# Keys and scores in one ring of three PSUM banks, three banks for projections, one attended sum kept back behind each score

## What was changed

Projections get three banks of their own, used in turn. Keys of a unit and the scores share a ring of three banks; a unit's keys take two places in it, one for each user pair of a quad (`v`), and keys and activations go in the order of `v`. A place is free once the activations (or the maximum) of the place three before it are done. VectorE does the last of the four attended sums of a unit with a score one stage later, behind the reciprocal.

```diff
-RING_BANKS = 4
+HIST_BANKS = 3
+RING_BANKS = 3
 def ring_order():
     for unit in range(UNITS):
-        yield "quad", 2 * unit
-        yield "quad", 2 * unit + 1
-        if unit in SCORED_IN:
-            yield "score", SCORED_IN[unit]
-    yield "score", LAST - 1
+        yield "keys", 2 * unit
+        yield "keys", 2 * unit + 1
+        if unit + KEY_LAG in SCORED_IN:
+            yield "score", SCORED_IN[unit + KEY_LAG]
+        if unit == UNITS - 2:
+            yield "score", LAST - 1
     yield "score", LAST
...
+        hist_ps = psum("hist_ps", [128, HIST_BANKS, 512])
         ring_ps = psum("ring_ps", [128, RING_BANKS, 512])
-        key_ps = psum("key_ps", [128, 2, 512])
...
# ScalarE, relu
-                for at in range(2):
-                    g = 2 * unit + at
-                    for v in range(2):
-                        act.activation(hidden[:, g % HID_SLOTS, v, :], banks[:, v, at * SEQ:(at + 1) * SEQ], ACT.Relu,
-                                       bias=query[:, 2 * g + v:2 * g + v + 1]).then_inc(relu_done, 1)
+                for v in range(2):
+                    for at in range(2):
+                        g = 2 * unit + at
+                        act.activation(hidden[:, g % HID_SLOTS, v, :], ring_bank("keys", 2 * unit + v)[:, at * SEQ:(at + 1) * SEQ],
+                                       ACT.Relu, bias=query[:, 2 * g + v:2 * g + v + 1]).then_inc(relu_done, 1)
...
# TensorE, project
-                    wait_bank("quad", g)
+                    wait(pe, masked_summed, 2 * (g - HIST_BANKS + 1))
...
# TensorE, wait_bank: what a place of the ring waits for
-                    if before == "quad":
-                        pe.wait_ge(masked_summed, 2 * (m + 1))
+                    if left == "keys":
+                        pe.wait_ge(relu_done, 2 * (m + 1))
                     else:
                         pe.wait_ge(max_ready, m + 1)
...
# TensorE, keys
                 pe.wait_ge(masked_summed, 4 * (unit + 1))
-                if unit < UNITS - 1:
-                    wait(pe, relu_done, 4 * unit)
-                banks = key_banks(unit)
-                for j in range(2):
+                for v in range(2):
+                    wait_bank("keys", 2 * unit + v)
+                for v in range(2):
                     for h in range(2):
-                        product = pe.matmul(banks[64 * j:64 * j + 64, h ^ j, 0:QCOLS], key_weights(h),
-                                            kept[64 * h:64 * h + 64, first:first + 2, h ^ j, :], start=True, stop=True)
+                        j = h ^ v
+                        product = pe.matmul(ring_bank("keys", 2 * unit + v)[64 * j:64 * j + 64, 0:QCOLS], key_weights(h),
+                                            kept[64 * h:64 * h + 64, first:first + 2, v, :], start=True, stop=True)
...
# VectorE, the loop over units
                     invert(SCORED_IN[unit - 1])
+                if unit - 1 in SCORED_IN and unit > DELAY:
+                    attended_sum(unit - DELAY - 1, (3,))
                 masked_sum(2 * unit)
                 if unit >= DELAY:
-                    attended_sum(unit - DELAY)
+                    attended_sum(unit - DELAY, (0, 1, 2) if unit in SCORED_IN else range(UNIT_PAIRS))
```

More of the change, by code:

```diff
@@ L148, in ring_bank @@
             return ring_ps[:, RING_AT[kind, n] % RING_BANKS, :]
-        z1_banks = RING_AT["quad", QUADS - 2] % RING_BANKS
-        z1 = ring_ps[:, z1_banks:z1_banks + 2, 0:HALF]
+        z1_at = RING_AT["keys", 2 * UNITS - 2] % RING_BANKS
+        z1 = ring_ps[:, z1_at:z1_at + 2, 0:HALF]
         z2, z3, z4 = (bank.rearrange("p (h n) -> p h n", h=2)
-                      for bank in (ring_bank("score", LAST - 1)[0:HID2], ring_bank("score", LAST - 1)[0:HID3],
-                                   ring_bank("score", LAST)[0:1]))
+                      for bank in (hist_ps[0:HID2, 2, :], hist_ps[0:HID3, 2, :], ring_bank("score", LAST)[0:1, :]))
         def superblock(unit):
@@ L160, in attn_banks @@
         def attn_banks(unit):
-            return key_ps if unit > FREE_AT and (unit - FREE_AT) % 2 == 1 else attn_ps
-        def key_banks(unit):
-            return ring_ps[:, z1_banks:z1_banks + 2, :] if unit == UNITS - 1 else key_ps
+            return hist_ps if unit > FREE_AT and (unit - FREE_AT) % 2 == 1 else attn_ps
         warmup_cleared = sem("warmup_cleared")
@@ L379, in _ @@
             act.wait_ge(cand_product, 1)
-            act.activation(cand[:, :], key_ps[:, 0, 0:HALF], ACT.Identity, bias=param("bi")).then_inc(cand_ready, 1)
+            act.activation(cand[:, :], ring_ps[:, 0, 0:HALF], ACT.Identity, bias=param("bi")).then_inc(cand_ready, 1)
             act.wait_ge(query_ready, 1)
@@ L402, in keep_busy @@
             def keep_busy():
-                pe.matmul(key_ps[:, 1, 0:QCOLS], warmup[:, 0:128], warmup[:, :], start=True, stop=True)
+                pe.matmul(ring_ps[:, 1, 0:QCOLS], warmup[:, 0:128], warmup[:, :], start=True, stop=True)
             def queries():
@@ L418, in queries @@
                 for h in range(2):
-                    product = pe.matmul(key_ps[64 * h:64 * h + 64, 0, 0:HALF], param("wi"),
+                    product = pe.matmul(ring_ps[64 * h:64 * h + 64, 0, 0:HALF], param("wi"),
                                         candT[:, h, :, :].rearrange("f g v -> f (g v)"), start=True, stop=True)
@@ L425, in whole_project @@
                 for h in range(2):
-                    product = pe.matmul(ring_bank("quad", g)[64 * h:64 * h + 64, 0:QCOLS], param("wi"),
+                    product = pe.matmul(hist_ps[64 * h:64 * h + 64, g, 0:QCOLS], param("wi"),
                                         history[:, 0, h, 2 * g:2 * g + 2, :].rearrange("f p s -> f (p s)"),
@@ L429, in whole_project @@
                 product.then_inc(hist_ready, 1)
[L431 to L434, removed]
-                    if before == "quad":
-                        pe.wait_ge(masked_summed, 2 * (m + 1))
-                    else:
-                        pe.wait_ge(max_ready, m + 1)
             def half_project(g, half):
@@ L443, in half_project @@
                 for h in range(2):
-                    product = pe.matmul(ring_bank("quad", g)[64 * h:64 * h + 64, 0:QCOLS], param("wi", rows),
+                    product = pe.matmul(hist_ps[64 * h:64 * h + 64, g % HIST_BANKS, 0:QCOLS], param("wi", rows),
                                         history[rows, unit % LOAD_SLOTS, h, 2 * at:2 * at + 2, :].rearrange("f p s -> f (p s)"),
@@ L460, in project, with wait_bank @@
                     half_project(g - 1, 1)
+            def wait_bank(kind, n):
+                at = RING_AT[kind, n] - RING_BANKS
+                if at >= 0:
+                    left, m = RING[at]
+                    if left == "keys":
+                        pe.wait_ge(relu_done, 2 * (m + 1))
+                    else:
+                        pe.wait_ge(max_ready, m + 1)
             def keys(unit):
@@ L494, in spread_attn @@
                 if unit == FREE_AT + 1:
-                    pe.wait_ge(relu_done, 4 * (UNITS - 1))
+                    pe.wait_ge(masked_summed, 2 * QUADS)
                 else:
@@ L530, in mlp_stage @@
                 if stage == 2:
-                    pe.wait_ge(max_ready, SUPERBLOCKS - 1)
                     pe.wait_ge(x1_ready, n + 1)
@@ L609, in masked_sum @@
                     dve.scalar_tensor_tensor(out=kept[:, g % KEPT_SLOTS, u, :], in0=item[:, :], scalar=pair_len[:, col:col + 1],
-                                             in1=ring_bank("quad", g)[:, u * SEQ:(u + 1) * SEQ], op0=ALU.is_lt, op1=ALU.mult,
+                                             in1=hist_ps[:, g % HIST_BANKS, u * SEQ:(u + 1) * SEQ], op0=ALU.is_lt, op1=ALU.mult,
                                              accum_out=hist_sum[:, col:col + 1]).then_inc(masked_summed, 1)
```

## The computation

```python
cand = candidate_features @ Wi + bi
hist = history_features @ Wi + bi
qh = cand @ Wq
kh = hist @ Wk
hidden = jax.nn.relu(qh[:, None, :] + kh)
scores = hidden @ Wv
scores = jnp.where(mask, scores, -1000000000.0)
attn = jax.nn.softmax(scores, axis=1)
interest = jnp.einsum('bs,bse->be', attn, hist)
avg = jnp.sum(hist * mask[:, :, None], axis=1) / lens
x = jnp.concatenate([interest, cand, avg], axis=1)
...
```

## The kernel as it stood

| | |
|---|---|
| time, median of 3 runs | 210.62 us (210.37 to 210.71) |
| the profiled execution | 210.84 us, its span 208.8 us |
| TensorE (PE) busy | 198.3 us, 95% |
| VectorE (DVE) busy | 175.7 us, 84% |
| ScalarE (ACT) busy | 105.9 us, 51% |
| GpSimd (POOL) busy | 68.8 us, 33% |
| granted TensorE clock, mean | 0.983 of full |

### Profiler output for the unedited kernel

How to read it: one execution, slowest core, us unless ns; L and a number is a source line. 1 busy time by engine, 2 the same in 40 slices (tenths; PEclk the granted TensorE clock), 3 DMA queues, 4 the chain that set the end, 5 groups by cost and what they waited for, 6 DMA issues and landing times.

```text
span 208.8 us, 7333 instructions
## 1 busy us (share of the span) xinstructions
PE 198.3 (95%) x2628; PEld 91.5 (44%) x2628; DVE 175.7 (84%) x1083; ACT 105.9 (51%) x304; POOL 68.8 (33%) x124
## 2 busy tenths in 40 slices
PE   7899999999999999999999999999999999995864
PEld 3334445445444544454544544454445454342430
DVE  1458569898989899998989898989999898989940
ACT  2225565554565454556555456545455655546533
POOL 7900060563224050606041322405060604125800
PEclk9999999999999999999999999999999999999985
DMA  6999999797969798897979797989789791000000
GB/s 189 396 423 415 417 404 368 261 314 258 339 227 336 266 307 306 277 335 250 339 245 318 257 344 226 310 280 326 294 295 332 224 338 76 3 3 2 3 0 0
DMA packets 10229, 53.78 MB, mean 258 GB/s; under 512 B 1105, under 2 KB 2001, under 8 KB 10194
## 3 DMA queue, kind: packets, MB, share of 16 engines
q1 hardware_dynamic: 9906, 52.95, 71.2%
q10 hardware_dynamic: 288, 0.37, 0.6%
HBM read 53.32 MB, written 0.00 MB: 255 GB/s over the span
## 4 chain that ended last, share of the span: by engine, by line
PE 84%; DVE 5%; DMA 4%; ACT 2%; issue 2%; POOL 1%; SPq 1%; DVEq 0%; ACTq 0%; POOLq 0%
PE ring_ps L444 41%; PE key_ps L472 22%; PE ring_ps L485 11%; PE attn_ps L503 6%; DMA history<-history_dram 4%; DVE scratch L622 3%; DVE kept L609 2%; PE ring_ps L541 1%; PE ring_ps L516 1%; PE ring_ps L533 1%; ACT hidden L341 1%; PE ring_ps L527 1%; ACT x L357 1%; ACT result L369 0%; SPq L235 0%
## 5 line engine op out<-in xcount | busy, mean ns | idle before, releaser
L341 ACT ACTIVATE hidden<-key_ps,query 128x200 f32<-128x200 f32 x252 | 87.2, 428 | 59.4 <-PE key_ps L472 59.3
L444 PE MATMUL ring_ps<-history,params 64*64 64x400 f32 x1008 | 113.2, 503 | 0.2
L609 DVE SCALAR_TENSOR_TENSOR kept<-item,lens,ring_ps 128x200 f32<-128x200 f32 x256 | 94.4, 419 | 19.2 <-PE ring_ps L444 17.3
L622 DVE CUSTOM_DVE_ANT_0 scratch<-attn_ps,kept 128x200 f32<-128x200 f32 x240 | 73.2, 361 | 1.7 <-PE attn_ps L503 1.7
L472 PE MATMUL key_ps<-kept,params 64*64 64x400 f32 x504 | 56.0, 512 | 0.2 <-DVE kept L609 0.2
L444 PEld LDWEIGHTS ring_ps<-history,params 64*64 64x64 f32 x1008 | 41.1, 132 | 28.9 <-issue 26.1
L286 POOL TENSOR_SCALAR attn<-weights,inv_sum 128x200 f32<-128x200 f32 x17 | 7.4, 433 | 121.6 <-DVE inv_sum L637 121.6
L472 PEld LDWEIGHTS key_ps<-kept,params 64*64 64x64 f32 x504 | 16.0, 131 | 34.8 <-DVE kept L609 28.9
L485 PE MATMUL ring_ps<-hidden,wv_rows 128*32 128x200 f32 x512 | 25.3, 336 | 1.5 <-ACT hidden L341 1.5
L503 PEld LDWEIGHTS attn_ps<-parts,spread 64*64 64x64 bf16 x480 | 13.7, 105 | 28.1 <-POOL parts L299 10.4
L503 PE MATMUL attn_ps<-parts,spread 64*64 64x200 bf16 x480 | 22.2, 250 | 1.0 <-POOL parts L299 0.7
(11 more groups left out here) (69 smaller groups left out, 60.3 us busy)
## 6 DMA issues: line engine op xcount, KB each, us to landing
history<-history_dram SPq DMA_DIRECT2D x63, 800.0 KB, 5.1
history<-history_dram SPq DMA_DIRECT2D x2, 400.0 KB, 5.0
candT<-candidates_dram SPq DMA_DIRECT2D x1, 256.0 KB, 5.8
params<-parameters_dram SPq DMA_DIRECT2D x1, 248.5 KB, 12.4
params<-parameters_dram ACTq DMA_DIRECT2D x1, 226.5 KB, 2.6
lens_raw<-lengths_dram ACTq DMA_DIRECT2D x1, 136.5 KB, 4.0
probability<-result SPq DMA_DIRECT2D x1, 2.0 KB
```

What stands on the lines that cost most here:

```text
L341: act.activation(hidden[:, g % HID_SLOTS, v, :], banks[:, v, at * SEQ:(at + 1) * SEQ], ACT.Relu, bias=query[:, 2 * g + v:2 * g + v + 1]).t ...
L444: product = pe.matmul(ring_bank("quad", g)[64 * h:64 * h + 64, 0:QCOLS], param("wi", rows), history[rows, unit % LOAD_SLOTS, h, 2 * at:2 * ...
L609: dve.scalar_tensor_tensor(out=kept[:, g % KEPT_SLOTS, u, :], in0=item[:, :], scalar=pair_len[:, col:col + 1], in1=ring_bank("quad", g)[:, ...
L622: dve.tensor_tensor_reduce(scratch[:, at, v, :], banks[:, at, v * SEQ:(v + 1) * SEQ], kept[:, q % KEPT_SLOTS, v, :], 1.0, 0.0, ALU.mult, A ...
```

## Timing with the edit

New time over old: 1.0085, so slower.

The kernel after takes 212.01 us (median of 6 runs, 211.56 to 212.77) against 210.42 us before (6 runs, 209.72 to 210.71): a ratio of 1.0085 with a 95% interval of 1.0061 to 1.0108. It is slower by 1.6 us.

A forecast was written before the change was run, and what follows sets the result against it. The prediction took VectorE to bound the steady part and the loop of keys and activations the start. From 210.6 us it took 1.8 us off for the start and added 0.7 us for bank waits: 209.5 us, range 208.3 to 211.0.

The forecast's parts named there:

- VectorE set the pace of the steady part: Steady stages without a score: VectorE needs 2.52 us, TensorE 2.4, the keys loop 2.48; the new ring removes a costless wait.
- the wait for the bank delay the spreading by 0.05 us a superblock: Steady part: three projection banks delay each score and the masked sum behind it by 0.05 us, 0.7 us over 14 superblocks.
- I let the projection start 0.05 us after the masked sum's end: Steady part: the masked sum ends 0.77 us into VectorE's stage, and the waiting projection starts at about 0.82.
- I had put it at 0.37 us: Steady part: projection, keys, projection (2.07 us) bring the spreading to 0.37 us into the next stage, against 0.32 before.
- the start gain 1.8 us: Start: keys released earlier, stage falls from 2.48 to 2.05 us; four intervals before the first score give 1.7, counted 1.8 us.
- I counted VectorE as having little to do at the start: Start, before attended sums exist: VectorE has little to do and the loop of keys and activations alone sets the pace.
- the attended sum kept back gain nothing: Around a score: the attended sum kept back fills a gap that is TensorE's to close, so it gains nothing.
- The way to the other side that I named: Three banks hold TensorE back 0.2 us or more per superblock, 2.8 us in all, ending at 211.6 us; slower 0.15.

## Looking back

### Why the prediction was wrong

The main cause of the measured outcome: three banks for projections make a projection wait for the masked sum three quads before it. That one wait, added to the kernel before with nothing else changed, took it from 210.6 to 213.4 us, and it costs 2.1 us between the first attended sum and the last maximum in every kernel that has it (165.2 us against 163.1 us). The change's own gain at the start, keys that no longer wait for all four activations, was nearly all lost again to a stop that the same wait made there, and the kernel ended 1.6 us slower (212.01 against 210.42 us).

In what follows a stage is VectorE's turn over one unit (about 2.5 us), and a superblock is four stages, the last of them with a score.

- The prediction had VectorE set the pace of the steady part, with the loop of keys and activations closing within it, so that freeing the keys would gain nothing there. Right as far as shown: with the wait of three banks in both, the old order of banks and the new one took the same time between the first attended sum and the last maximum (165.23 and 165.17 us).
- The prediction let the wait for the bank delay the spreading by 0.05 us a superblock, 0.7 us in all. This is the first step that failed: right mechanism, the term mis-sized. Measured, a superblock went from 11.32 to 11.45 us, and the steady part as a whole lost 2.1 us. I let the projection start 0.05 us after the masked sum's end, 0.82 us into the stage. In the trace it starts at 0.91 to 0.92 us, since 0.14 to 0.15 us lie between the end of VectorE's read (18.96, 100.98) and the matmul that waits for it (19.11, 101.12). The Trainium skill, "Perfetto Trace Analysis", section "DVE / Act Engine Instruction (TENSOR_ADD, Activation, etc)", has the reported end of such an instruction ahead of the time when its semaphore update is visible to all engines. The trace agrees in that order, with these 0.14 to 0.15 us; how much of them is the update isn't shown. The timeline of the kernel before had already shown such a delay: four activations end at 112.72 (111.34 and 1.38), and the keys that wait for them start at 112.87. The delay runs through projection, keys and projection (2.04 us), and both sides of the loop then pay. The spreading comes 0.39 us in place of 0.30 us into the stage with the score, and 0.43 us in place of 0.32 us into the plain stage ahead of it, where I had put it at 0.37 us; so each score comes 0.09 us later. And once in a superblock VectorE finds its third masked sum 0.04 us late, which I had put at nothing. Together that is 0.13 us a superblock. I had also counted superblocks alone: the last full one lost 0.3 us, where VectorE's work on the averages, 0.81 us, makes TensorE stop for 0.91 us.
- The prediction had the start gain 1.8 us. This is the second step that failed. In the kernel after, the stretch from the first keys to the first maximum took 13.13 us against 13.11: no gain; only the chain from there to the first attended sum was 0.25 us shorter. The gain existed: keys were 2.0 to 2.1 us apart as forecast, but for the one stop. But I counted VectorE as having little to do at the start and overlooked its reciprocal of 256 columns, 1.75 us. With three banks TensorE ran into it and stood for 1.21 us. With the reciprocal moved to a place where VectorE was idle, the stretch fell to 11.56 us; together with the chain behind it the start then gained 1.8 us (18.50 less 16.69), just the forecast. The same move in the kernel before gained nothing (210.45 us against 210.60), so the reciprocal costs only where three banks make TensorE wait for what stands behind it. Even with the move the new kernel took 210.99 us, not less than before (210.60), since 1.8 us at the start meet 2.1 us in the steady part.
- The prediction had the attended sum kept back gain nothing. Right: with it and without it the new kernel took 212.0 and 212.2 us, and VectorE lost 0.8 us around a score either way.
- The way to the other side that I named, three banks that hold TensorE back by 0.2 us or more in each superblock, 2.8 us in all and more than the start gives, is what happened in kind. That its 211.6 us lies near the measured 212.0 is luck in part: the steady part lost less than that, 2.1 us, but the start gave 0.2 us in place of 1.8 us, which carried the time past the top of my range, 211.0 us.

The sum by stretches: 0.02 less 0.25 at the start, plus 2.10, is 1.9 us, against 1.6 us measured, a difference smaller than the 1.2 us that the six runs of the kernel after span. Left out of it are the time up to the first keys, which hangs on when loads land (12.07 to 13.26 us among kernels that do the same there), and the last stretch, which goes with the clock.

### What to carry to other kernels

Where two engines walk abreast with about a tenth of a microsecond to spare in a 2.5 us stage, a bank taken from one of them is paid again and again, here 0.13 us in every superblock of 11.3 us, while a bank given to a place that doesn't set the pace is earned only where it does; so price the wait that a smaller ring adds before the wait that it removes. Price it with the delay from one engine to the next that the same trace shows, here 0.15 us. PSUM has a fixed eight banks (the Trainium skill, "PSUM — Partial Sum Buffer", section "Specifications (TRN2)"; both kernels use all eight), so in such a kernel a bank more for one ring is a bank less for another. When a ring gets shorter, look for the one long instruction on its consumer, anywhere in the program: 1.75 us once was nearly as much as all that the change had earned, and moving it into an idle stretch gave 1.0 to 1.2 us back.

### What the runs showed of the hardware

From the end of VectorE's read of an accumulator to the start of a matmul that waits for it passed 0.14 to 0.15 us (18.96 to 19.11 and 100.98 to 101.12), three times what I had taken. And a reciprocal of 256 columns held VectorE for 1.67 us, 6.5 ns a column (16.62 to 18.29, where the next instruction starts), where a masked sum of 200 columns held it for 0.34 us, 1.7 ns a column (18.54 to 18.88).
